# An attention and routed-experts kernel: the first passes rescheduled across engines, and ten bf16 products on a zeroed tile before the first projection

## The edit

- Ten bf16 products, 128 by 128 by 512, of a zeroed tile go into a PSUM bank ahead of TensorE's wait for the first key weights.
- In place of one normalisation of batches 3 to 7 on VectorE in pass 0, three groups (3 and 4, 5 and 6, 7) have their statistics on VectorE in passes 0 and 1, scale and shift on GpSimd, and the normalisation itself on ScalarE.
- The statistics of batches 1 and 2 stand earlier on VectorE. The product of `bo` and tanh moves from VectorE to ScalarE. The addition of that product to x becomes one instruction a batch on GpSimd in passes 1 to 4.
- The first part of the split maxima is taken by a `tensor_reduce` over one element in place of a `tensor_copy`.
- Keys and queries of batch 2 go to the banks of the transposed scores, and in pass 0 the projections of keys, queries and values, and some heads, stand in earlier units.
- The context of batch 3 is loaded before the parts of batch 2 are laid, and the maxima of pass 0 are laid before the last of those parts. On GpSimd some fills are in another order.

```diff
-FIRST_HEADS = ((0,), (1, 2, 3), (4,), (5, 6), (7, 8), (9,), (10,), (11, 12), (13, 14), (15,), (), ())
+FIRST_HEADS = ((0, 1), (2, 3), (4,), (5,), (6, 7), (8,), (9, 10), (11,), (12, 13), (14, 15), (), ())
...
-K_AT, Q_AT, V_AT = ((4, 5), (0, 1)), ((4, 6), (2, 3)), ((9, 10, 11), (7, 9, 10))
+K_AT, Q_AT, V_AT = ((2, 3), (0, 1)), ((4, 5), (2, 3)), ((6, 7, 8), (7, 9, 10))
...
-HI_AT, MID_AT, VE_AT, X2E_AT = ((7, 8), (2, 3)), ((10, 10), (6, 7)), ((11, 11), (9, 9)), 1
+HI_AT, MID_AT, VE_AT, X2E_AT = ((5, 5), (2, 3)), ((7, 7), (6, 7)), ((8, 8), (9, 9)), 1
...
+XN_AT, SHIFT_AT, STAT1_AT = (None, None, (0, 10), (1, 4), (2, 2)), (None, None, (0, 7), (0, 11), (1, 8)), \
+    (None, None, (0, 4), (0, 8), (1, 3))
...
         def k_psum(b):
-            return pj[:, :, 0:NK]
+            return (sT if b == 2 else pj)[:, :, 0:NK]
...
-        XN_TURNS = (((0, 1), st[0]), ((1, 3), misc), ((3, 5), st[0]), ((5, 7), st[1]), ((7, 8), misc))
+        XN_TURNS = (((0, 1), st[0]), ((1, 3), misc), ((3, 5), pv), ((5, 7), misc), ((7, 8), misc))
...
                 if t == 0:
+                    sp.wait_ge(s_v, 2)
+                    load_ctx(3)
                     sp.wait_ge(s_pad, 5)
-                    lay(2)
-                if t + 3 < B:
+                    lay(2, (0, 1))
+                if 1 <= t and t + 3 < B:
 
                     sp.wait_ge(s_v, 2 * t + 2)
                     load_ctx(t + 3)
                 if t < LAST:
                     sp.wait_ge(s_mrows, t + 1)
                     sp.dma_start(q6[MAXROW:128, t % RING, :, :], mrows[:, :]).then_inc(s_mrow, 16)
+                if t == 0:
+                    lay(2, (2,))
...
+            pe.wait_ge(s_idle, 1)
+            for _ in range(IDLE_PRODUCTS):
+                pe.matmul(misc[:, :], idle_b[:, 0:128], idle_b[:, :], start=True, stop=True)
             pe.wait_ge(s_wk, 16)
             pe.wait_ge(s_dconst, 1)
             project_k(0, 0)
...
+            def normalise_late(g):
+                act.wait_ge(s_shift1, g - 1)
+                for b in range(*XN_TURNS[g][0]):
+                    nc.scalar.activation(xn[:, b, :], x_sb[:, b, :], ACT.Identity, bias=shift1[:, b:b + 1],
+                                         scale=rs1[:, b:b + 1]).then_inc(s_xna, 1)
...
+            nc.scalar.mul(tbo[:, :], bo_sb[:, :], tanh_sb[:, 0:1]).then_inc(s_tbo, 1)
...
-                nc.vector.tensor_copy(mparts[:, 0, :], nmax[:, :]).then_inc(s_mhi, 1)
+                nc.vector.tensor_reduce(mparts[:, 0, :], nmax[:, :].unsqueeze(2), axis=AX.X, op=ALU.max)\
+                    .then_inc(s_mhi, 1)
...
+            nc.vector.memset(idle_b[:, :].bitcast(F32), 0.0).then_inc(s_idle, 1)
             nc.vector.memset(ctx_sb[96:128, 0, :, :], 1.0)
...
-            statistics(3, B)
...
-                    if t == 0 and n == 3:
-                        normalise(2, 3, B)
+                    for g in range(2, len(XN_TURNS)):
+                        if (t, n) == STAT1_AT[g]:
+                            statistics(*XN_TURNS[g][0])
...
-                    if t == 0 and n == 7:
-                        dve.wait_ge(s_tanh, 1)
-                        dve.wait_ge(s_bo, 16)
-                        nc.vector.tensor_scalar(tbo[:, :], bo_sb[:, :], tanh_sb[:, 0:1], None, ALU.mult)\
-                            .then_inc(s_tbo, 1)
...
+            def later_rstd(g):
+                lo, hi = XN_TURNS[g][0]
+                pool.wait_ge(s_stat, g + 1)
+                link(nc.gpsimd.tensor_scalar(less[:, lo:hi], mv1[:, lo:hi, 0], -1.0, None, ALU.mult))
+                link(rstd(ve1, mv1, rs1, lo, hi))
+                nc.gpsimd.tensor_tensor(shift1[:, lo:hi], less[:, lo:hi], rs1[:, lo:hi], ALU.mult)\
+                    .then_inc(s_shift1, 1)
...
                 if t == 0:
-                    pool.wait_ge(s_xn, B)
-                    pool.wait_ge(s_tbo, 1)
-                    nc.gpsimd.tensor_tensor(x_sb[:, :, :], x_sb[:, :, :],
-                                            tbo[:, :].unsqueeze(1).to_broadcast([NQ, B, D]),
-                                            ALU.add).then_inc(s_xbo, 1)
+                    later_rstd(3)
+                if 1 <= t <= 4:
+                    for b in (2 * t - 2, 2 * t - 1):
...
+                        nc.gpsimd.tensor_tensor(x_sb[:, b, :], x_sb[:, b, :], tbo[:, :], ALU.add)\
+                            .then_inc(s_xbo, 1)
```

More of the change, by code:

```diff
@@ L42 @@
 RING = 3
+IDLE_PRODUCTS = 10
 ROW = 2 * D + 2
@@ L99, in build @@
         ones_b = sb("ones_b", [128, NQ], BF16)
+        idle_b = sb("idle_b", [128, 512], BF16)
         wk_sb = sb("wk_sb", [128, 2, D])
@@ L126, in build @@
         ve1 = sb("ve1", [NQ, B])
+        less = sb("less", [NQ, B])
+        shift1 = sb("shift1", [NQ, B])
         rs1 = sb("rs1", [NQ, B])
@@ L177, in build @@
         sc = [ps(f"sc{i}", [128, 512]) for i in range(2)]
-        st = [ps(f"sT{i}", [128, 512]) for i in range(2)]
+        sT = ps("sT", [128, 2, 512])
+        st = [sT[:, i, :] for i in range(2)]
         pj = ps("pj", [128, 2, 512])
@@ L198, in build @@
         s_dconst = sem("vector_constants_ready")
+        s_idle = sem("zeros_ready")
         s_bq = sem("query_bias_parts_ready")
@@ L204, in build @@
         s_rstd = sem("rstd_ready")
-        s_xn = sem("xn_ready")
+        s_xn = sem("first_xn_ready")
+        s_shift1 = sem("shift_ready")
+        s_xna = sem("later_xn_ready")
         s_xnT = sem("xnT_in_psum")
@@ L287, in q_psum @@
                 return st[1][:, 0:2 * NQ].rearrange("p (m n) -> p m n", m=2)
-            return pj[:, :, NK:KQ]
+            return (sT if b == 2 else pj)[:, :, NK:KQ]
         def v_psum01(b):
@@ L329, in lay_queries, with lay @@
                           .then_inc(s_laid[b % RING], 16)
-            def lay(b):
-                for part, ready in enumerate((s_hi, s_mid, s_lo)):
+            def lay(b, parts=(0, 1, 2)):
+                for part in parts:
+                    ready = (s_hi, s_mid, s_lo)[part]
                     ahead = 3 if ready is s_lo else 0
@@ L419, in turn_xn @@
                 (lo, hi), bank = XN_TURNS[n]
-                pe.wait_ge(s_xn, hi)
+                if n < 2:
+                    pe.wait_ge(s_xn, hi)
+                else:
+                    pe.wait_ge(s_xna, hi - 3)
                 for b in range(lo, hi):
@@ L430, in project_k @@
                     pe.wait_ge(s_ctx[b % RING], 16 * (b // RING + 1))
-                    if b >= 1:
+                    if b == 2:
+                        pe.wait_ge(s_rest, 2)
+                    elif b >= 1:
                         pe.wait_ge(s_rest, 2 * b + 1)
@@ L435, in project_k @@
                 for c in range(2):
-                    mm = pe.matmul(pj[:, m, 0:NK], wk_sb[:, c, m * 128:(m + 1) * 128],
+                    mm = pe.matmul(k_psum(b)[:, m, :], wk_sb[:, c, m * 128:(m + 1) * 128],
                                    ctx_sb[:, b % RING, c, :], start=(c == 0), stop=(c == 1))
@@ L597, in _ @@
                                 pe.wait_ge(s_bq, 1)
-                                turn_xn(2)
-                                turn_xn(3)
                             if t == 1:
[L601 to L604, removed]
+                                pe.wait_ge(s_xnTe, 3)
                         for m in range(2):
@@ L607, in _ @@
                                 project_q(t + 2, m)
+                    for g in range(2, len(XN_TURNS)):
+                        if (t, n) == XN_AT[g]:
+                            if g > 2:
+                                pe.wait_ge(s_mrows, g - 2)
+                            turn_xn(g)
                     if 2 <= t < LAST and n == WO_AT:
+                        if t == 2:
+                            pe.wait_ge(s_xnTe, len(XN_TURNS))
                         through_wo(t - 2)
@@ L611, in _ @@
                         if n == at(V_AT, t)[0]:
-                            pe.wait_ge(s_rest, min(2 * t + 7, 2 * B + 1))
+                            pe.wait_ge(s_rest, min(2 * t + 7, 2 * B + 1) if t else 5)
                             pe.wait_ge(s_ve, 2 * t + 2)
@@ L637, in _ @@
                     if t < LAST and n == MAX_AT:
+                        if t == 1:
+                            pe.wait_ge(s_xnTe, 4)
                         turn_max(t)
@@ L841, in _ @@
             leave_mid_q(1)
+            act.wait_ge(s_tanh, 1)
+            act.wait_ge(s_bo, 16)
+            nc.scalar.mul(tbo[:, :], bo_sb[:, :], tanh_sb[:, 0:1]).then_inc(s_tbo, 1)
             for t in range(B):
                 for n in range(UNITS):
[L845 to L849, removed]
+                    for g in range(2, len(XN_TURNS)):
+                        if (t, n) == SHIFT_AT[g]:
+                            normalise_late(g)
+                        if (t, n) == XN_AT[g]:
+                            leave_xnT(g)
                     if t >= 1:
@@ L1084, in _ @@
             nc.vector.memset(q6_flat[:, 0, :].bitcast(F32), 0.0).then_inc(s_pad, 1)
-            dve.wait_ge(s_ident, 1)
```

(39 more changed lines are left out.)

## The program it belongs to

```python
x = x + jnp.tanh(g_xattn[0]) * attention(_layernorm(x), ctx_768, ctx_768, Wq, bq, Wk, bk, Wv, bv, Wo, bo)
x = x + jnp.tanh(g_ffn[0]) * experts(_layernorm(x), wg, W, b)

# attention: q = query @ Wq + bq, k = key @ Wk + bk, v = value @ Wv + bv, 16 heads
attn = softmax(einsum('bhqd,bhkd->bhqk', q, k) * SCALE, axis=-1)
out = einsum('bhqk,bhkd->bhqd', attn, v) @ Wo + bo

# experts: the best of 8 by softmax(x @ wg), at most 112 tokens an expert, in order of token
y = gate * (x @ W[e].T + b[e])
```

## Where the time went without the edit

| | |
|---|---|
| median of 3 runs | 213.05 us (212.9 to 213.84) |
| span of the profiled execution | 212.4 us |
| TensorE busy | 180.8 us (85%) |
| VectorE busy | 138.6 us (65%) |
| ScalarE busy | 80.8 us (38%) |
| GpSimd busy | 78.3 us (37%) |
| chain that ended last, by engine | PE 74%, DVE 16%, DMA 3%, issue 2%, ACT 2% |

### Its profile

How to read it: one execution, slowest core, us unless ns; L and a number is a source line. 1 busy time by engine, 2 the same in 40 slices (tenths; PEclk the granted TensorE clock), 3 DMA queues, 4 the chain that set the end, 5 groups by cost and what they waited for, 6 DMA issues and landing times.

```text
span 212.4 us, 4545 instructions
## 1 busy us (share of the span) xinstructions
PE 180.8 (85%) x1754; PEld 132.9 (63%) x1754; DVE 138.6 (65%) x325; ACT 80.8 (38%) x174; POOL 78.3 (37%) x96
## 2 busy tenths in 40 slices
PE   0899879288994999999999999898687859689993
PEld 0567535155782788788788787676375655448751
DVE  6124897982876588588588588649759612566463
ACT  2213323211671268268258258551273513112100
POOL 7302998560056002982601601600602550004640
PEclk9999969976997999999999999999999969999999
DMA  5946376672000844672664670569310526610201
GB/s 181 249 109 158 91 157 178 141 196 56 0 3 1 205 97 147 145 210 86 133 168 142 144 216 27 134 193 303 101 40 1 173 71 163 189 37 9 82 27 40
DMA packets 26477, 25.51 MB, mean 120 GB/s; under 512 B 9613, under 2 KB 24857, under 8 KB 26456
## 3 DMA queue, kind: packets, MB, share of 16 engines
q1 hardware_dynamic: 24754, 22.60, 40.7%
q0 software_dynamic: 864, 2.07, 3.2%
q10 hardware_dynamic: 838, 0.55, 0.8%
HBM read 8.36 MB, written 5.06 MB: 63 GB/s over the span
## 4 chain that ended last, share of the span: by engine, by line
PE 74%; DVE 16%; DMA 3%; issue 2%; ACT 2%; POOL 0%; SPq 0%; DVEq 0%; POOLq 0%
PE pj L436 12%; PE pv L514 10%; PE sT L499 9%; PE sc L471 9%; PE pj L457 9%; DVE nmax L955 5%; PE sc L695 4%; PE misc L528 4%; DMA ctx_sb<-in_ctxT 3%; PE pj L679 3%; PE pj L445 3%; DVE xn L918 2%; PE sc L457 2%; PE sT L695 2%; DVE mparts L962 1%
## 5 line engine op out<-in xcount | busy, mean ns | idle before, releaser
L955 DVE TENSOR_REDUCE nmax<-sc 112x1 f32<-112x375 f32 x128 | 67.1, 542 | 28.3 <-PE sc L471 25.7
L793 ACT ACTIVATE prob<-sT 125x448 f32<-125x448 f32 x96 | 49.9, 544 | 60.0 <-PE sT L499 59.6
L471 PE MATMUL sc<-k,q 126*112 126x375 bf16 x128 | 41.5, 342 | 9.8 <-DVE nmax L955 9.1
L499 PEld LDWEIGHTS sT<-q,k 128*125 128x125 bf16 x384 | 32.1, 139 | 8.0 <-issue 3.1
L1226 POOL TENSOR_SCALAR ve<-mv 112x1 f32<-112x1 f32 (+2 forms) x11 | 2.7, 249 | 91.2 <-DVE mv L1024 78.4
L499 PE MATMUL sT<-q,k 128*125 128x112 bf16 x384 | 35.0, 225 | 0.9 <-ACT prob L793 0.7
L436 PE MATMUL pj<-ctx_sb,wk_sb 128*128 128x375 f32 x64 | 29.3, 592 | 6.8 <-DMA ctx_sb<-in_ctxT 6.8
L471 PEld LDWEIGHTS sc<-k,q 126*112 126x112 bf16 x128 | 16.4, 132 | 18.9 <-DVE nmax L955 15.2
L457 PE MATMUL pj<-wv_sb,ctx_sb 128*125 128x256 f32 x84 | 23.2, 408 | 0.0
L514 PE MATMUL pv<-prob,v_sb 125*32 125x112 f32 x768 | 22.7, 269 | 0.0
L436 PEld LDWEIGHTS pj<-ctx_sb,wk_sb 128*128 128x128 f32 x64 | 14.3, 233 | 13.2 <-issue 8.4
(11 more groups left out here) (148 smaller groups left out, 243.2 us busy)
## 6 DMA issues: line engine op xcount, KB each, us to landing
k<-parts_k SPq DMA_DIRECT2D x42, 187.5 KB, 2.9
q<-parts_q SPq DMA_DIRECT2D x45, 56.0 KB, 2.4
ctx_sb<-in_ctxT SPq DMA_DIRECT2D x8, 281.2 KB, 3.8
wT_sb<-in_wT SPq DMA_DIRECT2D x8, 256.0 KB, 3.1
slots<-xin SPq DMA_DIRECT2D x1, 1799.0 KB, 8.2
k<-parts_k SPq DMA_DIRECT2D x12, 93.8 KB, 2.3
xin<-slots SPq DMA_DIRECT2D x8, 112.9 KB, 2.2
xin<-slots SPq DMA_DIRECT2D x8, 112.0 KB, 2.2
```

The lines of the kernel that those rows point to most:

```text
L471: pe.matmul(sc[i % 2][0:NQ, 0:NK], q6[0:MAXROW, b % RING, h, :], k6[0:MAXROW, b % RING, h, :], start=True, stop=True).then_inc(s_sc, 1)
L499: mm = pe.matmul(st[n % 2][0:CK, j * NQ:(j + 1) * NQ], k6[:, b % RING, h, c * CK:(c + 1) * CK], q6[:, b % RING, h, :], start=True, stop=True)
L793: nc.scalar.activation(prob[0:CK, n, :], st[n % 2][0:CK, 0:4 * NQ], ACT.Exp, scale=SCALE).then_inc(s_p, 1)
L955: nc.vector.tensor_reduce(nmax[:, h:h + 1], sc[i % 2][0:NQ, 0:NK], axis=AX.X, op=ALU.max, negate=True).then_inc(s_max, 1)
```

## Forecast, written ahead of the run

The prediction took the chain of waits that leaves TensorE waiting in the first 70 us as the limit the change acts on. It summed 10 + 1.5 + 2.5 = 14 us, so 213.05 - 14 = 199 us, range 193.5 to 206 us.

## Timing with the edit

Run time went down by 5.3%.

The kernel after takes 202.87 us (median of 4 runs, 201.0 to 204.42) where the kernel before takes 213.06 us: a ratio of 0.9469, with a 95% interval of 0.9386 to 0.9553, so 10.2 us less. The span of its profiled execution is 202.6 us, against 212.4 us.

A forecast was written before the change was run, and what follows sets the result against it.

The forecast's parts named there:

- four long items: First 70 us: normalisation, bias product, late context load, cast of maxima leave the chain; 11.8 us gross, counted as 10 us.
- a clock that stays up with fewer holes: Passes 0 and 1: fewer holes should keep TensorE's clock up, for perhaps 1.5 us.
- the ten products: Before pass 0, in the wait for the first context: raise TensorE's clock, some 6 us of TensorE time, counted as 2.5 us.
- SyncE's issues of key parts: Before pass 0: issued one after another up to 20.5 us, six in 3.85 us, holding back most of some 6 us.
- the reduction would be short: Pass 1, sixteen maxima: replacing a 3.15 us cast, the reduction was expected to be as short as its size.
- Passes that should only shift: The later passes, where TensorE is full: they should only shift, with all 14 us won ahead of them.
- The rival: Passes 1 and 2: TensorE waits for probabilities and parts, the 14 us return as waits, 214.5 us; slower given 0.02.

## Looking back

### Why the prediction came out as it did

The forecast was 199 us, by a sum of 14 us: 10 for four long items that leave the chain, 1.5 for a clock that stays up with fewer holes, and 2.5 for the ten products. The measured change is 10.2 us, to 202.87 us. The direction and the range held. None of the three terms came out at its size, and a loss at the end stood in none.

The main cause of the gain is two things of like size, both ahead of pass 1. The ten products raise TensorE's clock before its first real work, and the first scores start at 16.48 us instead of 21.94: 5.5 us. The new order takes pass 0, from the first scores to the copy of its turned maxima on VectorE, from 24.7 to 18.1 us: 6.6 us. (Times of "maxima" below are those of that copy at the end of a pass.) Each part does its own share: the products alone, put into the kernel before, started its first scores at 16.93 us, 5.0 us earlier, and left its pass 0 at 26.5 us; the change without the products has its pass 0 at 18.3 us. Which pieces of the new order shorten pass 0, and by how much each, was not run. From the end of pass 0 the kernel stands 12 to 13 us earlier until late in the last pass.

**The ten products: 2.5 us forecast, 5.5 measured at the first scores.** The step that failed is that SyncE's issues of key parts would hold most of it back. They moved with their parts. The first six start at 8.12 us instead of 9.46 and take 3.86 us instead of 5.20, as in the kernel before the queue waited 1.8 us for a part; the next six end at 17.76 us instead of 20.47; and in both kernels the first scores start about where the key products ahead of them end. What the products are worth also depends on when the clock would have risen without them. It rose near 19 us in the trace before; with the change without the products one trace shows it by 9.5 us and its first scores at 17.97 us, 1.5 us behind those with them. That kernel's runs lie from 203.05 to 210.88 us, and one run of the kernel before, of which no trace was kept, took 208.83 us at a mean granted clock of 0.967 (0.960 in the trace before). So 5.5 us is the worth in this pair of traces, and some part of it is chance. In the time of the whole kernel the products alone gained nothing clear of the spread (211.6 to 212.85 us, beside 208.83 to 218.6 for the kernel before). With them the clock was up by the end of the first key products in all five traces taken (1.50 to 1.95 us for them, where two traces without show 2.84).

The Trainium skill's page "TensorE: Matmul & The Clock Gate" says, in "What's actually happening", that the low clock is the default and that activity lifts it. The traces agree: the same two key products take 2.84 us with an idle engine ahead of them and 1.50 us behind the ten.

**The four long items: 10 us forecast.** The normalisation (4.00 us), the bias product (1.40), the late context load (3.25) and the cast of pass 1 (3.15) are all gone from the chain, as the prediction said, and none of TensorE's waits from 16 to 56 us is for ScalarE with its new work. The step that failed is the price: their 11.8 us were counted as time lost to TensorE, less 1.8 for VectorE's maxima. But TensorE worked beside them: it was busy for 6.47 of these 11.80 us and idle for 5.3. From the first scores to the maxima of pass 2 its idle time fell by 5.2 us, from 11.2 to 6.0, and its busy time by 2.0. That makes the 7.2 us by which this stretch got shorter, where 11.5 were forecast for it together with the clock.

That the reduction would be short, which was only supposed, held: 0.17 us where the cast took 3.14. In the kernel before, that cast ended with GpSimd's fill (66.30 and 66.27 us), and casts of this kind took 0.175 us in the median of seven, while the reduction takes 0.17 us beside GpSimd's addition.

By the Trainium skill's page "SBUF — State Buffer", section "Who interferes with whom", copies and casts on VectorE can claim a pair of ports that it shares with GpSimd, and one of the two then blocks, while a reduction on this chip does not. The trace agrees, with the numbers just given; the change with the cast put back was not run.

**The clock in passes 0 and 1: 1.5 us forecast.** The step that failed is that fewer holes would keep the clock up. From 20 to 90 us it is at the lower level for 13.6 us in both kernels. TensorE worked for 12.7 us of that time before and for 10.9 after (summed from stretches of 0.25 us); at half the clock that is 0.9 us won, an estimate from these sums. In the kernel after one low stretch, from about 21.5 to 25 us, lies in pass 0, where the keys of batch 2 take 4.54 us, against 2.96 in a trace in which the clock stayed up. Another, from about 35 to 45 us, lies in pass 1. There TensorE sits idle for 2.7 us, from 37.5 us until the laid maxima, copied into the queries by a small load, arrive at 40.2 us. This wait did not make the clock fall: it was down before it, from 35.2 us on, with TensorE on the keys of batch 3, after 2 us (32 to 34 us) in which TensorE was busy for 0.75. Eight more products on zeros in that wait had the clock up again by 38.5 us, and pass 1 took 17.7 us instead of 20.7, so about 3 us hang on its staying low in this pair of traces; three others of the new order without those eight have 18.7, 19.9 and 21.7 us.

The chain has the maxima waiting behind SyncE's issues. That this is what the wait is for is not shown: issued by ScalarE at once, they landed after 5.16 us instead of 2.31, and TensorE started 5.5 us behind the maxima as it had before (5.6). In that trace TensorE was not free until 0.48 us before it started, as its keys had waited 1.40 us for a context. What holds that small load in the DMA engines stays open.

**"Passes that should only shift".** This was true from the maxima of pass 2 to the start of the output product of batch 6, which is the product with `Wo` (84.6 us after, 84.4 before), and false behind it: from that product to the end it takes 46.8 us, not 44.1. The clock is at 0.50 from about 158 to 168 us in the kernel after, and the first products of the experts take 3.71 us instead of 1.93. Of seven traces, four have the long end (46.0 to 47.2 us), with and without the new order, so it does not come with the new order alone. Two without products near the end have 44.1 and 44.2 us, and with such products, which kept the clock at 1.00, it took 42.6 us: the low clock costs this stretch 2.6 us by the one and at most 4.2 by the other. The run with those products did not get faster as a whole, because its added wait came ahead of the last output product. What made the clock fall is not shown; ahead of it TensorE had been idle from 156.9 us on. So of the 14 us forecast, 12.7 were there at pass 2, and 2.9 of them were gone at the end of the profiled execution, the slowest of the four.

The rival, that probabilities and parts would wait for each other in passes 1 and 2 and the 14 us come back, did not come: pass 2 takes 16.1 us, 17.1 before, and pass 1 20.7 us, 20.2 before. Its price is also not its own sum, since 14 us that come back give 213 us and not 214.5.

The forecast of 14 us was thus near the stage where the change acts, by errors that cancel (3 us too little at the start, 4.3 too much behind it), and 4 us too high at the end. That the measured time lies in the range owes something to luck.

### What to carry to other kernels

A long item on the chain is not all idle time of the engine that limits the kernel: read how much that engine worked beside it (6.47 of 11.80 us here) before counting its length as a gain. Where equal products take 2.84 or 1.50 us by the clock, compare the granted clock of both kernels through to the end: fewer holes left the low time of the first passes as it was (13.6 us), and the low time near the end grew. A queue that is full of issues may be waiting for what feeds it (1.8 us here); see what its issues waited for before counting it as a limit. When a small load is moved to another queue, look at when it lands, and at whether the engine that needs it would have been free sooner.

### What the runs showed of the hardware that was not expected

- The profile's granted clock is 1.00 for the first 20 us of the kernel before, while its products take twice as long as later (2.84 us for four key records against 2.69 us for eight). So the row does not tell the level at the start, and durations of equal products do. The Trainium skill's page "TensorE: Matmul & The Clock Gate", in "Seeing it yourself", warns that these clock records can be unreliable; this trace agrees.
- TensorE worked on float32 products from 5.38 us, with short breaks, to about 19 us before its clock rose in one trace, and from 5.70 us to about 9.4 us in another, with the same first products.
- The load of 32 rows of maxima, 7 KB, took 2.31 us to land when issued behind others and 5.16 us when issued 3.9 us earlier from another queue, in another run.
